# Sums over the expert groups by adding DMAs, with a fold of four matmuls and a new order of steps

## The chip, the cores and the metric

The kernel runs on one core of one Trainium2 chip. The metric is the device time of one execution in microseconds, the median of several runs. The profile is one further execution with the hardware profiler on.

## What is computed

The reference is one block of a network on x of shape 4 x 2048 x 256: a mixing layer (layer norm, time shift, a decaying weighted average along time, a spiking neuron, then a channel mix), and then a layer of 16 small experts on 8 heads of 32 channels. The change lies in the experts, whose reference is, cut to what matters:

```python
h = x @ Wm + bm
t = h.reshape(bs * L_ * H, HD)                     # H = 8 heads, HD = 32
w = softmax(t @ expert_emb); topw, topi = top_k(w, 2)
hmid = gelu(einsum('td,edi->tei', t, W1) + b1)     # E = 16 experts, I = 128
eo = einsum('tei,eio->teo', hmid, W2) + b2
sel = take_along_axis(eo, topi[:, :, None], axis=1)
comb = (sel * topw[:, :, None]).sum(axis=1)        # weighted sum over the experts
out = comb.reshape(bs, L_, d) @ Wo + bo
```

The kernel computes every expert for every token and multiplies by a weight that is zero outside the top two. Everything is float32 (the first expert matmul in fp32r with the value split in two).

## The kernel before, in words

**Chunks.** Time is cut into 16 chunks of 128 steps, for all 4 batches at once: 512 tokens. A chunk goes through four parts: `mix` (a function of that name on each engine), `channel`, `experts` (with `second` on TensorE and ScalarE) and `tail`. The four parts work on different chunks at once: the loop iteration n does mix(n), channel(n-1), experts(n-2) and tail(n-3). 13 iterations run in a loop (list `MERGED`); before it stand `FIRST`, `FILL1`, `FILL2`, behind it `DRAIN1`, `DRAIN2`, `TAIL`, written out.

**Order.** Each engine runs its own stream, and in each the steps stand in the order of these lists of labels: `run` (L81) takes the labels one by one, and an engine emits the piece of code that has this label. So a list sets how steps of different chunks interleave on TensorE, VectorE, ScalarE, GpSimd and the SP queue. Engines wait for each other by semaphores only, and each engine works its stream strictly in order.

**Labels that matter here.** Per chunk, 64 turns: `l0` to `l63` on TensorE (L1140), the first expert matmul of one pair of heads and one expert, into one of two PSUM tiles `hp`; `e0` to `e63` on ScalarE (L578), the gelu from `hp` into one of eight slots `g`. Four turns make a unit of four experts: `y0`, `y0_` to `y15`, `y15_` on TensorE (L1160), the second matmul, into PSUM tile `rp`; `c0` to `c15` on VectorE (L983), which adds the bias, multiplies by the routing weights `wbs` and writes the product into SBUF tile `cw`. `w0` to `w15` are the loads of `wbs` on the SP queue (L349, four DMAs of 128 KB a unit, double-buffered). Units come in four pairs of heads q = 0 to 3, with four groups gg of experts each; rows of a unit are four experts x 32 channels.

**Folds.** `q0` and `q1` on TensorE (`combine`, L1120) sum over the experts: a matmul with the 0/1 matrix `stack` [128, 32] adds the four row blocks, and PSUM accumulates over the four groups. Each has 4 x 4 matmuls and covers two pairs of heads, eight tiles of `cw`. `q0` stands inside the chunk after unit 7, `q1` in the next iteration. ScalarE copies the two halves out (`cb0` L585, `cb1` L590), TensorE multiplies by `Wo` (`out`, L1175), VectorE adds the bias (`z`, L990), and the statistics of z go to GpSimd (`n5`). `y0` of the next chunk may write `rp` only when z has read it.

**End of an iteration.** `wT` on TensorE transposes the routing weights, `wc` on ScalarE copies them, `ws` on the SP queue stores them (L338). `sp0` and `sp1` (L323) are 16 DMAs of 64 KB each that spread the tokens of the next chunk into `ts`, which the turns read; sp1 waits for the end of turn 63. `d2` (L868) and `mx2` (L877) on VectorE mix the input of the channel part, and mx2 waits until `ts` has landed since it overwrites its source; `r2` (weights `fwr`) and `f0` to `f3` (`fwk`) on TensorE read the result. `u` multiplies by `wo`, `ft` is a small transposition.

GpSimd has only small operations on 128 x 4 tiles in the loop: `sm0`, `sm1` and `n5`, which are powers and products for layer norms.

The two places before:

```python
for gg in range(NG):                                               # combine, L1123
    for r in range(4):
        t = te.matmul(rp[HD * r:HD * r + HD, c, :], stack[:, :], cw[:, (r // 2) * NG + gg, r % 2, :],
                      start=gg == 0, stop=gg == NG - 1)
```

## Time and profile before

| | |
|---|---|
| median of 3 runs | 2317.15 us (2316.94 to 2319.96) |
| profiled execution | 2326.23 us, its span 2324.4 us |
| granted TensorE clock, mean | 0.979 |
| TensorE (PE) busy | 2121.8 us, 91% of the span |
| weight loads (PEld) | 935.4 us, 40% |
| VectorE (DVE) | 1447.0 us, 62% |
| ScalarE (ACT) | 1483.1 us, 64% |
| GpSimd (POOL) | 138.8 us, 6% |
| DMA | 220.44 MB in 119720 packets, mean 95 GB/s |

How to read it: busy time is the union of an engine's instructions; matmuls are pipelined and overlap, so a group's count times its mean is more than its busy time. "Idle before" is time in which the engine stood still just ahead of such an instruction, with what released it. Of DMAs the profile gives the time from issue to landing. The 220 MB are the weights of the experts for VectorE above all (1024 issues of 128 KB).

### The profile page before, as it was taken

Reading aid. Unit: us, or ns where it says so; the run is one execution under the profiler, and the core shown is the slowest. Engines: PE = TensorE matmul, PEld = TensorE weight load, DVE = VectorE, ACT = ScalarE, POOL = GpSimd, SP = SyncE. Lnnn points to the kernel's source line nnn. Section 1 sums busy time; section 2 is a strip of 40 time slices with the busy share of each in tenths; the row PEclk is TensorE's granted clock in tenths of the full one; section 3 lists DMA queues with packets and bytes.
Section 4 is the critical chain, followed back from the end, with each engine's and each line's share of the span. In section 5 each row is a group of like instructions: output and inputs, shape, how many; then the busy total and the mean of one; then the engine's idle time right before and its main releaser. Section 6 shows DMA issues by size and latency. Waiting matters only on the chain. (4 is left out here: it accounts for less than half of the span.)

```text
span 2324.4 us, 32128 instructions
## 1 busy us (share of the span) xinstructions
PE 2121.8 (91%) x9824; PEld 935.4 (40%) x9824; DVE 1447.0 (62%) x1956; ACT 1483.1 (64%) x1520; POOL 138.8 (6%) x333
## 2 busy tenths in 40 slices
...
DMA packets 119720, 220.44 MB, mean 95 GB/s; under 512 B 34496, under 2 KB 64064, under 8 KB 119616
## 3 DMA queue, kind: packets, MB, share of 16 engines
q1 hardware_dynamic: 119616, 219.42, 32.7%
...
## 5 line engine op out<-in xcount | busy, mean ns | idle before, releaser
L578 ACT ACTIVATE g<-hp,b1t 128x1024 f32<-128x1024 f32 x1024 | 1093.2, 1113 | 550.1 <-PE hp L1140 528.1
L1140 PE MATMUL hp<-ts,w1s 128*128 128x512 f32 x2048 | 745.9, 469 | 52.7 <-ACT g L578 47.8
L983 DVE SCALAR_TENSOR_TENSOR cw<-rp,b2t,wbs 128x1024 f32<-128x1024 f32 x256 | 328.4, 1283 | 394.9 <-PE rp L1160 314.1
L1140 PEld LDWEIGHTS hp<-ts,w1s 128*128 128x128 f32 x2048 | 349.5, 189 | 498.4 <-ACT g L578 269.7
L1160 PE MATMUL rp<-g,w 128*32 128x512 f32 x4096 | 508.9, 602 | 24.4 <-DVE comb L990 11.9
L1049 PE MATMUL mp<-c,fwk 128*128 128x512 f32 x512 | 245.2, 603 | 9.2 <-ACT AT L502 4.9
L1089 PE MATMUL mp<-c,fwv 128*128 128x512 f32 x512 | 229.4, 592 | 1.3 <-ACT c L551 1.3
L1160 PEld LDWEIGHTS rp<-g,w 128*32 128x32 f32 x4096 | 101.3, 109 | 279.7 <-issue 241.8
L1089 PEld LDWEIGHTS mp<-c,fwv 128*128 128x128 f32 x512 | 96.8, 189 | 102.1 <-issue 97.2
L1049 PEld LDWEIGHTS mp<-c,fwk 128*128 128x128 f32 x512 | 94.4, 190 | 105.8 <-issue 80.3
L1125 PE MATMUL rp<-cw,stack 128*32 128x512 f32 x1024 | 118.2, 602 | 3.3 <-DVE cw L983 2.8
L1049 PE MATMUL mp<-s,wo 128*128 128x512 f32 x128 | 67.7, 656 | 46.1 <-DVE last_y L846 42.7
L837 DVE RECIPROCAL s<-s 128x1024 f32<-128x1024 f32 x16 | 104.7, 6544 | 0.1
L890 DVE COPY c<-last_v 128x8 f32<-128x8 f32 x16 | 2.8, 175 | 159.8 <-PE mp L1089 159.8
L551 ACT ACTIVATE c<-mp 128x1024 f32<-128x1024 f32 x64 | 65.4, 1022 | 42.1 <-PE mp L1049 41.8
L885 DVE TENSOR_TENSOR c<-c 128x1024 f32<-128x1024 f32 x64 | 78.0, 1219 | 16.3 <-ACT c L551 13.0
L877 DVE SCALAR_TENSOR_TENSOR c<-c,vecs,AT 128x512 f32<-128x512 f32 x64 | 43.8, 746 | 61.0 <-DMA ts<-c 60.9
L1049 PE MATMUL mp<-c,fwr 128*128 128x512 f32 x128 | 64.0, 627 | 12.7 <-DVE c L877 12.7
L1049 PE MATMUL mp<-s,wk 128*128 128x512 f32 x128 | 62.9, 618 | 5.2 <-DVE s L801 3.6
L801 DVE SCALAR_TENSOR_TENSOR s<-s,vecs,AT 128x512 f32<-128x512 f32 x96 | 67.2, 745 | 0.5
L1049 PE MATMUL mp<-s,wv 128*128 128x512 f32 x128 | 59.9, 593 | 2.4 <-ACT s L518 2.4
L1049 PE MATMUL mp<-c,wm 128*128 128x512 f32 x128 | 59.9, 593 | 1.8 <-ACT c L554 1.8
...
## 6 DMA issues: line engine op xcount, KB each, us to landing
wbs<-wd SPq DMA_DIRECT2D x1024, 128.0 KB, 2.6
ts<-c SPq DMA_DIRECT2D x512, 64.0 KB, 2.0
xt<-in_L_attn_x SPq DMA_DIRECT2D x16, 512.0 KB, 4.2
c<-in_L_attn_x SPq DMA_DIRECT2D x16, 512.0 KB, 4.5
xps<-c SPq DMA_DIRECT2D x16, 512.0 KB, 3.0
xpf<-xps SPq DMA_DIRECT2D x16, 512.0 KB, 4.0
out<-comb SPq DMA_DIRECT2D x16, 512.0 KB, 5.2
...
```

The lines of the kernel that those rows point to most:

```text
L551: sc.activation(kk[r], mp[:, :, :], ACT.Relu).then_inc(s["relu"], 1)
L578: sc.activation(g[:, i % GS], hp[i % 2][:, :, :], ACT.Gelu, bias=b1t[:, e:e + 1]).then_inc(s["g_ok"], 1)
L801: q.did(ve.scalar_tensor_tensor(blk(dst, k), blk(D, k), vec(m, k), before(blk(AT, k)), ALU.mult, ALU.add))
L837: q.did(ve.reciprocal(DEN, DEN))
L877: q.did(ve.scalar_tensor_tensor(blk(dst, k), blk(D2, k), vec(tm, k), before(blk(AT2, k)), ALU.mult, ALU.add))
L885: ve.tensor_tensor(kk[r], kk[r], kk[r], ALU.mult).then_inc(s["sq"], 1)
L983: ve.scalar_tensor_tensor(cw[:, u % CW], rp[:, :, :], b2t[:, gg:gg + 1], wbs[:, i], ALU.add, ALU.mult).then_inc(s["c_ok"], 1)
L1049: t = te.matmul(mp[:, m, :], w[:, k, c:c + P], rhs[:, k, :], start=k == 0, stop=k == nk - 1)
L1089: t = te.matmul(mp[:, h, :], fwv[:, k, h * P:(h + 1) * P], kk[r][:, k % 2, :], start=k == 0, stop=k == FB - 1)
L1125: t = te.matmul(rp[HD * r:HD * r + HD, c, :], stack[:, :], cw[:, (r // 2) * NG + gg, r % 2, :], start=gg == 0, stop=gg == NG - 1)
L1140: t = te.matmul(hp[i % 2][:, h, :], w1s[:, e, :], ts[:, 2 * q + h, :], start=True, stop=True)
L1160: t = te.matmul(rp[HD * j:HD * j + HD, i, :], w2[:, EG * gg + j, :], g[:, (EG * u + j) % GS, i, :], start=True, stop=True)
```

## The change

Per chunk, the sum over the four groups is no longer made by TensorE. There are four tiles `acc`, one for each pair of heads. The product of a pair's first group is written by VectorE straight into `acc` (c0, c4, c8, c12). The other twelve go into a ring of four tiles `cw` (before: eight), and for each GpSimd issues one DMA of 512 KB that adds the tile into `acc` (new steps a1 to a3, a5 to a7, a9 to a11, a13 to a15). Adds into one `acc` wait for each other's landing; ahead of each stands a one-column operation on the tile `mark`, which the adding DMA follows. A fold waits for the third add of both of its pairs and has four matmuls in place of sixteen. `q0` stands after unit 9 in place of unit 7 (Q0_AT = 44 turns). All six lists of labels but `FIRST` are new; of `MERGED` the first line is shown, the others of its lines and the other lists are left out.

```diff
@@ -26,6 +26,10 @@
 SHIFT = 3
 GS = 8
 CW = 8
+TMP = 4
+ADD = 3 * 16
+ADDS = 12
+Q0_AT, CB0_AT = 44, 43
 WB = 2
 HALF_TS = 16 * 16
 
@@ -36,46 +40,48 @@
 TAIL = "xb q1 cb1 out z n5 fz st".split()
 
 
-MERGED = """l0 w0 e0 w1 l1 e1 q1 l2 l3 cb1 out z r2 e2 xl l4 e3 e4 l5 e5 r2_ rr l6 y0 e6 f0 l7 e7 f0_ y0_ l8 g0 f1 l9 e8 c0
...
+MERGED = """l0 w0 l1 e0 xl e1 l2 l3 e2 e3 l4 l5 r2 e4 e5 r2_ l6 l7 rr f0 f0_ e6 l8 xb q1 g0 e7 s0 f1 f1_ cb1 st0 w1 out z g1
...
@@ -88,7 +94,7 @@
     assert not any(heads), heads
 
 
-START = {"fin": 1, "cm_ps": 1, "ap5": 1, "l1_ps": 33, "x_out": 16, "g_ok": 2}
+START = {"fin": 1, "cm_ps": 1, "ap5": 1, "l1_ps": 33, "x_out": 16, "g_ok": 2, "mark": 1}
 
 
 READ_OUT = {"t1": ("c_t", SHIFT, (2, 3)), "k": ("kvr", 3, (1, 1)), "v": ("kvr", 3, (2, 2)), "r": ("kvr", 3, (3, 3)),
@@ -175,6 +181,7 @@
         eps4 = sb("eps4", [P, B])
         one4 = sb("one4", [P, B])
         tick = sb("tick", [P, 3])
+        mark = sb("mark", [P, 1])
 
         stats_a, stats_f, stats_s = (sb(n, [P, B, 6]) for n in ("stats_a", "stats_f", "stats_s"))
         mv_a, mv_f, mv_s = (sb(n, [P, B, 2]) for n in ("mv_a", "mv_f", "mv_s"))
@@ -208,7 +215,8 @@
 
         ts = sb("ts", [P, H, N], F32R)
         g = sb("g", [P, GS, 2, N])
-        cw = sb("cw", [P, CW, 2, N])
+        cw = sb("cw", [P, TMP, 2, N])
+        acc = sb("acc", [P, NP, 2, N])
         wbs = sb("wbs", [P, WB, 2, N])
         comb = sb("comb", [P, KB, N])
 
@@ -223,7 +231,7 @@
         names = """w_a w_b w_c w_d prep wpre konst x_in st0 sm0 sm1 ap0 t1_ps a_t c_t d1 mix1 k_ps kvr wkv act_wkv
         u_ps f1_ps lif1 d2 mix2 r2_ps er2 fk_ps relu sq kv_ps gate
         f2_ps lif2 t4_ps y_ok xr_in xp_out xb_in pj_ps t_ok t0_ok t1_ok tl0 tl1 ts0_in ts1_in lg_ps route exps
-        wt_ps wt_ok wd_out wb0 wb1 l1_ps g_ok l2_ps c_ok cm_ps cm_ok o_ps fin st5 sm5 ap5 x_out slow"""
+        wt_ps wt_ok wd_out wb0 wb1 l1_ps g_ok l2_ps c_ok mark acc0 acc1 acc2 acc3 cm_ps cm_ok o_ps fin st5 sm5 ap5 x_out slow"""
         s = {n: sem(n) for n in names.split()}
         block = ctx.enter_context(nc.Block())
 
@@ -393,6 +401,7 @@
             def settle():
                 pool.wait_ge(s["konst"], k[0])
 
+            pool.sem_inc(s["mark"], START["mark"])
             for t in (ident, stack):
                 did(pl.memset(t[:, :], 0.0))
             did(pl.memset(half[:, :, 1:TS], 0.5))
@@ -467,7 +476,16 @@
                 yield from ()
 
             def experts(m):
-                yield from ()
+                for u in range(UNITS):
+                    q, gg = u // NG, u % NG
+                    if gg:
+                        yield f"a{u}"
+                        pool.wait_ge(s["c_ok"], m * UNITS + u + 1)
+                        if gg > 1:
+                            pool.wait_ge(s[f"acc{q}"], m * ADD + 16 * (gg - 1))
+                        pool.wait_ge(s["mark"], START["mark"] + m * ADDS + 3 * q + gg - 1)
+                        pl.tensor_tensor(mark[:, :], one4[:, 0:1], one4[:, 0:1], ALU.mult).then_inc(s["mark"], 1)
+                        pl.dma_start(acc[:, q], cw[:, (3 * q + gg - 1) % TMP], accum_op=ALU.add).then_inc(s[f"acc{q}"], 16)
 
             def tail(m):
                 yield "n5"
@@ -968,7 +986,7 @@
                 q.did(ve.tensor_tensor(wgt, hh, xx, ALU.mult))
                 q.end()
 
-            def experts(m):
+            def experts(m, first=False):
                 uses = [0] * WB
                 per = [len(range(i, UNITS, WB)) for i in range(WB)]
                 for u in range(UNITS):
@@ -977,11 +995,15 @@
                     i = u % WB
                     uses[i] += 1
                     dve.wait_ge(s[f"wb{i}"], (m * per[i] + uses[i]) * 16 * EG)
-                    if u % CW == 0:
-                        dve.wait_ge(s["cm_ps"], START["cm_ps"] + m * 2 + u // CW)
-                    gg = u % NG
-                    ve.scalar_tensor_tensor(cw[:, u % CW], rp[:, :, :], b2t[:, gg:gg + 1], wbs[:, i],
-                                            ALU.add, ALU.mult).then_inc(s["c_ok"], 1)
+                    q, gg = u // NG, u % NG
+                    j = 3 * q + gg - 1
+                    if gg == 0:
+                        dve.wait_ge(s["cm_ps"], START["cm_ps"] + m * 2 - 1 + q // 2)
+                    elif not first or j >= TMP:
+                        taken = (j - TMP) % (3 * NP)
+                        dve.wait_ge(s[f"acc{taken // 3}"], m * ADD - (ADD if j < TMP else 0) + 16 * (taken % 3 + 1))
+                    ve.scalar_tensor_tensor(cw[:, j % TMP] if gg else acc[:, q], rp[:, :, :], b2t[:, gg:gg + 1],
+                                            wbs[:, i], ALU.add, ALU.mult).then_inc(s["c_ok"], 1)
 
             def tail(m):
 
@@ -1004,7 +1026,7 @@
             prepare_a()
             run(FIRST, mix(0, first=True), prepare_b())
             run(FILL1, mix(1), channel(0, first=True))
-            run(FILL2, mix(2), channel(1), experts(0))
+            run(FILL2, mix(2), channel(1), experts(0, first=True))
             with dve.Fori(3, NCH) as n:
                 run(MERGED, mix(n), channel(n - 1), experts(n - 2), tail(n - 3))
             run(DRAIN1, channel(NCH - 1), experts(NCH - 2), tail(NCH - 3))
@@ -1119,11 +1141,13 @@
 
             def combine(m, c):
 
-                pe.wait_ge(s["c_ok"], m * UNITS + CW * c + CW)
-                for gg in range(NG):
-                    for r in range(4):
-                        t = te.matmul(rp[HD * r:HD * r + HD, c, :], stack[:, :], cw[:, (r // 2) * NG + gg, r % 2, :],
-                                      start=gg == 0, stop=gg == NG - 1)
+                for q in range(2 * c, 2 * c + 2):
+                    pe.wait_ge(s[f"acc{q}"], m * ADD + ADD)
+                if c == 0:
+                    pe.wait_ge(s["c_ok"], m * UNITS + Q0_AT // EG - 1)
+                for r in range(4):
+                    t = te.matmul(rp[HD * r:HD * r + HD, c, :], stack[:, :], acc[:, 2 * c + r // 2, r % 2, :],
+                                  start=True, stop=True)
                 t.then_inc(s["cm_ps"], 1)
 
             def experts(m):
@@ -1152,7 +1176,7 @@
                                 pe.wait_ge(s["fin"], START["fin"] + m)
                             else:
                                 pe.wait_ge(s["c_ok"], m * UNITS + u)
-                            if u == CW:
+                            if u == Q0_AT // EG - 1:
                                 pe.wait_ge(s["cm_ok"], m * 2 + 1)
                         else:
                             yield f"y{u}_"
@@ -1160,7 +1184,7 @@
                             t = te.matmul(rp[HD * j:HD * j + HD, i, :], w2[:, EG * gg + j, :],
                                           g[:, (EG * u + j) % GS, i, :], start=True, stop=True)
                     t.then_inc(s["l2_ps"], 1)
-                    if u == CW - 1:
+                    if u == Q0_AT // EG - 2:
                         yield "q0"
                         combine(m, 0)
 
```

How steps moved, at three places of the loop. Rows of registers, waits and branches are left out, so `...` marks only what else is left out.

**TensorE, from the start of a loop iteration** (`hp0`, `hp1` the turns, `stack` the fold, `fo` the matmul `out`, `fwr` and `fwk` those of the channel part, `w2` units). Before:

```order
L1140 MATMUL hp0<-ts,w1s 128x512 x2
L1140 MATMUL hp1<-ts,w1s 128x512 x2
L1125 MATMUL rp<-cw,stack 32x512 x16
...
L1175 MATMUL rp<-fo,comb 128x256 x8
L1049 MATMUL mp<-c2,fwr 128x512 x2
```

Now, where six turns stand ahead of `fwr`:

```order
L1164 MATMUL hp0<-ts,w1s 128x512 x2
L1164 MATMUL hp1<-ts,w1s 128x512 x2
...
L1071 MATMUL mp<-c2,fwr 128x512 x2
...
L1071 MATMUL mp<-c3,fwk 128x512 x4
L1164 MATMUL hp0<-ts,w1s 128x512 x2
L1149 MATMUL rp<-acc,stack 32x512 x4
L1071 MATMUL mp<-c3,fwk 128x512 x4
L1199 MATMUL rp<-fo,comb 128x256 x8
```

The second fold of a chunk has moved from behind turn 1 to behind turn 8, past both halves of `fwr` and of the first `fwk`; `out` follows it by one `fwk` step, and another one stands between `out` and the first unit.

**VectorE, the end of a loop iteration** (`s,mx` reads `u`, `fm` and `flag` the test of the spikes, `c<-AT` is d2, `c<-c,vecs,AT` is mx2). Before:

```order
L852 TENSOR_SCALAR s,mx<-mp 128x8x128
L983 SCALAR_TENSOR_TENSOR cw<-rp,b2t,wbs 128x1024
L768 TENSOR_REDUCE fm<-mp 1x1
L770 TENSOR_SCALAR flag<-fm,dirty 1x1
...
L868 TENSOR_TENSOR c<-AT 128x1024
L877 SCALAR_TENSOR_TENSOR c<-c,vecs,AT 128x512 x4
```

Now:

```order
L870 TENSOR_SCALAR s,mx<-mp 128x8x128
L786 TENSOR_REDUCE fm<-mp 1x1
L788 TENSOR_SCALAR flag<-fm,dirty 1x1
...
L886 TENSOR_TENSOR c<-AT 128x1024
L895 SCALAR_TENSOR_TENSOR c<-c,vecs,AT 128x512 x4
L1005 SCALAR_TENSOR_TENSOR cw<-rp,b2t,wbs 128x1024
```

The chunk's last product, c15, has moved behind mx2. The list for GpSimd ends with the add a14, the operations of sm1 and the add a15.

**SP queue, the end of a loop iteration.** Before:

```order
L349 DMA wbs<-wd 32x1024
L338 DMA wd<-c 128x512
L323 DMA ts<-c 32x512 x16
```

Now:

```order
L346 DMA wd<-c 128x512
L331 DMA ts<-c 32x512 x16
L357 DMA wbs<-wd 32x1024
```

The four loads of w15 have moved behind the 16 DMAs of sp1; those of w14 stand ahead of the store `wd` in both.

## Rows read from the trace of the kernel before

**Rows 1.** The page, costliest groups: busy, mean ns | idle before, releaser.

```profile
L578 ACT ACTIVATE g<-hp,b1t 128x1024 f32<-128x1024 f32 x1024 | 1093.2, 1113 | 550.1 <-PE hp L1140 528.1
...
L1125 PE MATMUL rp<-cw,stack 128*32 128x512 f32 x1024 | 118.2, 602 | 3.3 <-DVE cw L983 2.8
```

**Rows 2.** Windows, the loop: PE, PEld, DVE, ACT, POOL busy (x), clock, DMA share, GB/s.

```profile
335.00:2110.00 1775.00, 1702.84 (x8017) 760.65 (x8016) 1169.29 (x1583) 1210.20 (x1240) 103.08 (x236) 1.00 0.34 99
```

**Rows 3.** Who TensorE waited for, 335 to 2110 us: total, times, longest.

```profile
PE hp L1140 <- ACT g L578: 39.9, 78, 0.8
PE rp L1160 <- DVE comb L990: 11.4, 12, 1.3
PE mp L1049 <- DVE c L877: 6.7, 13, 1.4
```

**Rows 4.** Timeline of TensorE: start, us; a fold, and a group of eight.

```profile
1244.28 1.07 PE L1160 MATMUL rp<-g,w 128*32 128x512 f32 x8
...
1278.69 3.64 PE L1125 MATMUL rp<-cw,stack 128*32 128x512 f32 x32
```

**Rows 5.** Timeline of TensorE across an iteration's end; first a pair for scale.

```profile
1222.96 3.70 PE L1049 MATMUL mp<-s,wr 128*128 128x512 f32 x8
1226.10 1.50 PE L1140 MATMUL hp<-ts,w1s 128*128 128x512 f32 x4
...
1272.52 0.71 PE L1140 MATMUL hp<-ts,w1s 128*128 128x512 f32 x2
1273.44 1.98 PE L1049 MATMUL mp<-s,wo 128*128 128x512 f32 x4 [0.20 <-ACT c L569]
1275.36 1.92 PE L1160 MATMUL rp<-g,w 128*32 128x512 f32 x16
...
1277.43 1.19 PE L1140 MATMUL hp<-ts,w1s 128*128 128x512 f32 x4
...
1287.29 1.98 PE L1049 MATMUL mp<-c,fwr 128*128 128x512 f32 x4 [0.39 <-DVE c L877]
```

**Rows 6.** Timeline over the same end: SP queue and VectorE.

```profile
1273.67 0.38 SPq L338 DMA_DIRECT2D wd<-c  x1
...
1274.23 10.03 SPq L323 DMA_DIRECT2D ts<-c  x16
...
1284.98 3.96 SPq L349 DMA_DIRECT2D wbs<-wd  x8
1285.75 2.74 DVE L877 SCALAR_TENSOR_TENSOR c<-c,vecs,AT 128x512 f32<-128x512 f32 x4 [4.01 <-DMA ts<-c]
```

**Rows 7.** The page, DMA: queue share; issues with KB each, us to landing.

```profile
q1 hardware_dynamic: 119616, 219.42, 32.7%
...
wbs<-wd SPq DMA_DIRECT2D x1024, 128.0 KB, 2.6
...
xps<-c SPq DMA_DIRECT2D x16, 512.0 KB, 3.0
...
out<-comb SPq DMA_DIRECT2D x16, 512.0 KB, 5.2
```

**Rows 8.** Groups of GpSimd, smallest and largest operations named: mean ns.

```profile
L427 POOL TENSOR_TENSOR tiny_a<-tiny_a,nhalf 128x4 f32<-128x4 f32 x16 | 27.3, 1705 | 1.3
...
L452 POOL TENSOR_TENSOR tiny_c<-one,mv_a 128x4 f32<-128x4 f32 x16 | 4.3, 270 | 0.0
```

**Rows 9.** Timeline of VectorE and TensorE in the two drains.

```profile
2209.58 1.28 DVE L983 SCALAR_TENSOR_TENSOR cw<-rp,b2t,wbs 128x1024 f32<-128x1024 f32 x1 [1.93 <-issue]
...
2219.70 3.64 PE L1125 MATMUL rp<-cw,stack 128*32 128x512 f32 x32 [0.28 <-DVE cw L983]
...
2297.30 1.28 DVE L983 SCALAR_TENSOR_TENSOR cw<-rp,b2t,wbs 128x1024 f32<-128x1024 f32 x1 [3.40 <-PE rp L1160]
...
2305.40 1.28 DVE L983 SCALAR_TENSOR_TENSOR cw<-rp,b2t,wbs 128x1024 f32<-128x1024 f32 x1 [2.13 <-PE rp L1160]
...
2306.74 3.64 PE L1125 MATMUL rp<-cw,stack 128*32 128x512 f32 x32 [1.40 <-DVE cw L983]
```

More of the change, by code:

```diff
@@ new lines @@
+dl ap4 w8 a5 fl2 ex r_ l36 c7 y8 a6 l37 re w9 y8_ t4 ex2 e36 e37 l38 l39 pq e38 e39 l40 c8 xs y9 w10 yt e40 y9_
+nm a7 c9 a9 l41 e41 l42 pj l43 e42 e43 y l44 e44 q0 cb0 w11 l45 e45 l46 e46 y10 pj_ l47 y10_ l48 th e47 tl0 c10
+l49 e48 l50 e49 e50 l51 a10 e51 tl1 l52 w12 lg y11 y11_ l53 u c11 y12 e52 ra y12_ e53 rb l54 e54 c12 l55 l56 e55
+l57 y13 e56 l58 e57 sp0 w13 l59 w14 e58 y13_ rc rd l60 e59 l61 wT e60 e61 c13 l62 wc l63 y14 ws y14_ sp1 c14 e62
+u_ e63 y15 li y15_ ft a11 a13 fl w15 a14 sm1 d2 mx2 c15 a15""".split()
@@ L60 @@
-l45 e44 e45 pj_ l46 c9 y th l47 e46 y10 w10 tl0 y10_ e47 c10 l48 e48 w11 l49 l50 e49 tl1 l51 e50 e51 lg l52 w12
-ra y11 y11_ l53 u e52 c11 rb y12 e53 y12_ l54 l55 e54 w13 e55 sp0 c12 l56 w14 l57 e56 l58 y13 e57 l59 e58 rc l60
-y13_ e59 l61 e60 e61 rd c13 l62 wT wc l63 sm1 w15 y14 ws y14_ c14 sp1 e62 u_ e63 y15 li y15_ c15 ft fl d2 mx2""".split()
-DRAIN1 = """w0 l0 l1 q1 e0 xb e1 l2 cb1 l3 out r2 w1 z e2 e3 l4 l5 e4 e5 r2_ rr l6 y0 f0 l7 e6 e7 f0_ g0 y0_ f1 l8 l9 f1_ e8
-c0 e9 y1 l10 g1 e10 f2 f2_ g2 l11 w2 n5 l12 y1_ f3 e11 e12 c1 l13 f3_ e13 g3 l14 s0 e14 l15 e15 y2 y2_ l16 c2
@@ L76 @@
-w9 e39 l40 l41 y9 e40 e41 l42 l43 e42 y9_ l44 c9 e43 l45 e44 e45 y10 l46 l47 e46 y10_ e47 w10 l48 l49 c10 y11
-e48 e49 w11 l50 l51 y11_ e50 e51 l52 e52 c11 l53 y12 w12 l54 e53 w13 l55 y12_ e54 e55 l56 c12 l57 e56 y13 l58
-e57 l59 e58 y13_ l60 e59 c13 l61 e60 y14 e61 w14 l62 e62 l63 e63 y14_ c14 y15 y15_ w15 c15""".split()
+FILL1 = """r2 r2_ rr f0 f0_ g0 xl st0 sm0 ap0 t1 at ct d1 mxk mxv f1 mxr s0 f1_ g1 f2 s1 f2_ g2 f3 f3_ s2 g3 kv s3 kv1 kv2
+kv3 gt xf li2 ap3 k ap4 k_ ke v o dl v_ ve ft2 ex r fl2 r_ re pq t4 ex2 xs yt pj pj_ nm th tl0 tl1 lg sp0 ra rb
```

61 lines of the change are left out of this document (32 added, 29 removed).

## Prediction, made before the changed kernel ran

> **What bounds the kernel now.** I read the stages first. In the 1775 us of the 13 loop iterations (136.5 us each) TensorE is busy for 1702.84 us, 96%, at full granted clock; ScalarE has 1210, VectorE 1169 and the DMA engines a share of 0.34 [rows 2]. So time taken from TensorE shows in the end unless something fills the hole. Then who TensorE waits for there [rows 3]: 39.9 us on the gelu of the experts, 11.4 us on the sum z (VectorE L990), 6.7 us on the mix that feeds `fwr` (VectorE L877); per iteration 3.1, 0.9 and 0.5 us. ScalarE's gelu takes 1.113 us per turn [rows 1], so wherever turns stand with little other work between them, ScalarE sets the pace. Third, the timeline shows one fold, 32 records in 3.64 us, and a group of eight records of the same shape in 1.07 us [rows 4]. Last, the end of an iteration on TensorE and on the SP queue [rows 5, 6], because the change moves the end of the sum's chain into it.
>
> **The folds.** L1125 has 1024 records [rows 1], 32 per fold, so 32 folds. The new fold is four matmuls instead of 16, a group of eight records: 3.64 - 1.07 = 2.57 us less each, 32 x 2.57 = **82.2 us** less work for TensorE. The first reader of the four partial sums is now a DMA that adds into `acc`, issued by GpSimd.
>
> **What an add costs.** No row shows an adding DMA, nor one issued by GpSimd. Call A the time from the end of the VectorE operation that fills `cw` to the landing of its add. It moves 512 KB. Lower end: it costs what the fastest issue of that size does, `xps` 3.0 us [rows 7], plus the small `mark` operation, 0.27 us [rows 8], so 3.3. Upper end: the slowest of that size, `out` 5.2 us [rows 7], plus a second reading of 512 KB (1.8, below), plus GpSimd's description of it at the price of its longest operation, 1.7 us [rows 8]. The second reading is worked out from the queue: 219.42 MB took 32.7% of 2324.4 us, so 0.524 MB takes 1.8 us of all sixteen engines [rows 7]. That makes 8.7. I take 5.5: `xps` is the nearest row, since it too starts in SBUF, 3.0, plus 1.8 because the add must read what it adds to, plus 0.7 for `mark` and the description.
>
> Rule against row: the Trainium skill, Collectives: The Full Stack (The bandwidth ceiling), says that an adding transfer is slow for its two source reads, not for the addition, and gets about half of a copy's rate. No run here shows it yet. The skill's DMA: Bandwidth & Descriptors (Anatomy of one DMA, SWDGE) instead fits a GpSimd DMA by 2.0 us plus bytes over 436 GB/s, which is an estimate of 3.2 us for this size, and would put the sum at the case "fast adds" below.
>
> **Traffic.** The adds are 192 x 1.8 = 349 us of all engines, 15% of the span, or 30% if each counts twice; the share goes from 33% to between 48 and 63% [rows 7]. That is room enough, so I cost it at nothing by itself. If it did delay the landing of `ts` at the iteration's end, each microsecond would cost 13.
>
> **The end of an iteration, which pays.** Let L be the end of turn 63 on TensorE, 1272.52 + 0.71 [rows 5]. In the new order TensorE then does y14 (1.85, as y15), half of `wo` (1275.36 - 1273.44 = 1.92), y15 and the transposition (1277.43 - 1275.36 = 2.07), then turns 0 to 5, the first two in 1.26 and four at ScalarE's 1.11: it is ready for `fwr` at L + 11.6. The SP queue issues 16 `ts` DMAs for 10.03 us, and VectorE's L877 started 1285.75 - 1274.23 = 11.5 us after the first [rows 6]. `wT` now stands before turn 62, so they start at about L + 0.5 (before it was L + 1.0, 0.56 behind the `wd` issue). L877 starts at L + 12.0 and `fwr` 1.54 later, 1287.29 - 1285.75 [rows 5, 6]: L + 13.5. A wait of 1.9 us in place of 0.5: 13 x 1.4 = **18 us** lost.
>
> c15, the last product of the chunk, used to stand before L877 and the loads of its weights ahead of `ts`. Now c15 stands behind L877, and w15 behind the 16 `ts` DMAs. w15 begins 10.75 us after them (1284.98 - 1274.23), takes half of 3.96 to issue and 2.6 to land [rows 6, 7]: L + 15.8. c15 takes 1.28 [rows 9]: L + 17.1. The last add lands at L + 22.6. TensorE meets fold 1 after `fwr` (8 records, 3.14 to the next start, 1226.10 - 1222.96 [rows 5]), turns 6 and 7 (1.26), `fwk` (3.14) and turn 8 (0.6): L + 21.7. So 0.9 us of wait, 13 x 0.9 = **12 us** lost. Behind that wait on TensorE stand `out` and y0, so z and gelus 8 on also come later; that is the same delay, counted once.
>
> The two halves of `fwk` that now stand between `out` and y0 (3.14 us) cover z, so the 11.4 us of [rows 3] go: **-11.4**.
>
> **Fold 0** waits for the third add of its second pair, issued after c7, and TensorE reaches it two units later; a unit is 136.5 / 16 = 8.5 us, so 17 us against at most two adds in chain, 11 us. Cost 0; the cover is gone at A = 8. The ring of four `cw` tiles asks c to wait for the add four earlier, at least four units back: 0. GpSimd is 103 us busy of 1775 [rows 2]; n5 stands before a1 and sm1 between a14 and a15, while c15 is over 10 us away: 0.
>
> **The drains.** There the units come 4.7 us apart, closer than A, and three adds in chain end 3A after c13 (unless c15 sets it). Tail: c13 ends at 2297.30 + 1.28 = 2298.6 [rows 9], so 2315.1, against a fold that began at 2306.74: **+8.4**. Second to last chunk: 2209.58 + 1.28 + 16.5 = 2227.4 against 2219.70 [rows 9], 7.7 later, of which up to two gelus (2 x 1.11) moved ahead of it take something off; I take **+6**.
>
> **Sum:** -82.2 + 18 + 12 - 11.4 + 6 + 8.4 = -49.2 us. The profiled execution took 2326.2 us (span 2324.4), so 2277.0 there; the median of the runs is 9.1 us lower, so 2317.15 - 49.2 = **2268 us**. Each microsecond of A costs 13 + 3 + 3 = 19 us.
>
> **Rivals.**
> *Fast adds* (A = 3.3, no second reading). Fold 1 does not wait (-12), the tail is 3.2 and the drain about 2: -82.2 + 18 - 11.4 + 2 + 3.2 = -70.4, 2247 us. For it: `xps` at 3.0 [rows 7]. Against: an add must read two places.
> *ScalarE takes the room.* Fold 0 moves into turns 38 to 50, where TensorE already waits on gelus [rows 3]; its 13 x 2.57 = 33 us could come back as more of the 39.9. Then 2301 us. For it: gelus alone are 64 x 1.11 = 71 us per iteration. Against: ScalarE is 68% busy [rows 2].
> *Slow adds* (the other side). If reading the addend, reading the sum and writing each cost an `xps`, A is 9 to 10. Place: fold 1 of each iteration, then both drains. The point from which it decides is -49.2 / 19 = 2.6 above 5.5, A = 8.1; at A = 10 it is -49.2 + 19 x 4.5 = +36, 2353 us. For it: the add is one chain c15, GpSimd, DMA, TensorE with nothing to hide it but the 4.6 us between L + 17.1 and L + 21.7; and no row shows such a DMA. Against: at 5.5 there is little to pay.
> *The change does less than it says* (the fold of four stays near 3.64 because the adds wait, or gains and waits cancel): 2317. Against: eight records of that shape took 1.07 [rows 4].
>
> **How the numbers follow.** Forecast 0.38, fast adds 0.18, ScalarE 0.15, slow adds 0.21, cancelled 0.08. A measurement of this kernel tells 0.2% (4.6 us) from no change. Faster: 0.38 + 0.18 + 0.15 and a little of the last case, 0.73. Same: 0.06. Slower: 0.21. The range's low end is fast adds with half of the 39.9 us of gelu waits gone by the new order, 2247 - 20 = 2227, taken as 2230. Its high end is A at its upper bound, 2268 + 19 x 3.2 = 2329, taken as 2330; what is left out is mostly the slow case beyond it.
>
> **What would show it.** Right: L1125's successor at 1.07 us per group of eight, about 30 us busy in all; `acc<-cw` landing such that A is near 5.5; TensorE waiting on the add before fold 1 about 1 us per iteration and on L877's successor about 2; no wait on z; VectorE's wait for `wbs` before c15; iterations of 136.5 - 5.1 + 1.4 = 132.8 us; a tail of about 8 us between c15 and the last fold. Wrong: a fold 1 wait of over 5 us in each iteration (slow adds); gelu waits up from 39.9 to above 60 (ScalarE); `ts` landing later beside a13 and a14.

## The result and the profile after

The changed kernel takes **2468.1 us** (median; 2458.1 to 2469.9) against 2318.6 us for the kernel before in the same session (2316.9 to 2320.9): ratio 1.063, 95% interval 1.061 to 1.066. It is 6.3% slower, where 2.1% faster was forecast, and outside the range. Its profiled execution has a span of 2465.9 us, 141.5 more than before.

From its page: costliest groups (busy, mean ns | idle before, releaser), the queues (packets, MB, share of all engines), and issues with KB and us to landing.

```profile
L596 ACT ACTIVATE g<-hp,b1t 128x1024 f32<-128x1024 f32 x1024 | 1082.8, 1116 | 510.0 <-PE hp L1164 447.6
...
L488 POOL DMA_DIRECT2D acc<-cw x192 | 170.7, 889 | 41.1 <-issue 36.4
...
q1 hardware_dynamic: 119616, 219.42, 31.9%
q0 software_dynamic: 27648, 100.68, 21.8%
...
wbs<-wd SPq DMA_DIRECT2D x1024, 128.0 KB, 2.7
acc<-cw POOLq DMA_DIRECT2D x192, 512.0 KB, 5.5
...
xps<-c SPq DMA_DIRECT2D x16, 512.0 KB, 5.4
```

Against [rows 1, 7]: gelu is the same, the new queue takes 21.8% of all engines' time, and stores of 512 KB land later (`xps` 5.4 for 3.0). An add takes 0.218 x 2465.9 / 192 = 2.8 us of all sixteen engines (I had 1.8, or 3.6 if it counts twice).

Who TensorE waited for over the whole execution, and the loop's window, to set beside [rows 2, 3]:

```profile
PE hp L1164 <- ACT g L596: 86.5, 219, 1.6
PE mp L1071 <- DVE c L895: 57.9, 16, 6.8
...
PE rp L1184 <- DVE cw L1005: 32.2, 20, 2.9
PE rp L1149 <- DMA acc<-cw: 24.3, 3, 10.2
```

```profile
335.00:2210.00 1875.00, 1714.94 (x7358) 741.54 (x7356) 1163.43 (x1572) 1193.04 (x1235) 318.71 (x546) 0.97 0.56 137
```

Over the whole execution the kernel before has 47.8 us on gelus (93 times) and 12.7 on the mix. TensorE waits for z once in place of 13 times (0.5 us for 11.9). A fold waits for an add three times only, all in the two drains (8.7, 5.4, 10.2 us). This window of the loop has a DMA share of 0.56 for 0.34 and a mean granted clock of 0.97 for 1.00.

**Where the time sits.** The mix at an iteration's end (L877, now L895) is a good marker: its first record after 325 us and the one 13 iterations later cut the span in three. For the changed kernel these are the two lines of VectorE's timeline:

```profile
331.56 2.74 DVE L895 SCALAR_TENSOR_TENSOR c<-c,vecs,AT 128x512 f32<-128x512 f32 x4 [8.63 <-DMA ts<-c]
...
2208.45 2.74 DVE L895 SCALAR_TENSOR_TENSOR c<-c,vecs,AT 128x512 f32<-128x512 f32 x4 [0.23 <-DVE c L886]
```

Read in the same way for the kernels that the argument rests on (us; "per iteration" is the second column over 13; "after" is span less marker):

| kernel | 13 iterations | per iteration | after |
|---|---|---|---|
| before | 1769.5 | 136.1 | 222.7 |
| changed | 1876.9 | 144.4 | 257.5 |
| e1, no adds, new order | 1813.1 | 139.5 | 222.0 |
| e2, adds of 32 columns | 1813.8 | 139.5 | 229.3 |
| e8, copies for adds | 1826.2 | 140.5 | 231.2 |
| e13, last pair small | 1860.1 | 143.1 | 237.9 |
| e14, last pair whole | 1850.3 | 142.3 | 242.3 |
| e15, small in drains | 1874.4 | 144.2 | 229.7 |
| e16, e1 with folds of 16 | 1863.8 | 143.4 | 232.2 |
| e3, new order, TensorE sums | 1889.0 | 145.3 | 238.4 |
| e5, old order, no adds | 1785.8 | 137.4 | 216.2 |
| e9, e5 with folds of 16 | 1769.5 | 136.1 | 223.2 |
| e12, e7 without adds | 1816.7 | 139.7 | 221.0 |

So the change lost 107 us in the loop (8.3 per iteration) and 35 behind it.

**The end of an iteration.** TensorE, then SP, of the changed kernel; compare [rows 5, 6].

```profile
1042.43 1.98 PE L1071 MATMUL mp<-s,wo 128*128 128x512 f32 x4
1044.35 1.92 PE L1184 MATMUL rp<-g,w 128*32 128x512 f32 x16
1046.20 0.27 PE L1089 MATMUL mp<-ident,mx 128*1 128x128 f32 x1
1046.43 1.19 PE L1164 MATMUL hp<-ts,w1s 128*128 128x512 f32 x4
1048.36 0.73 PE L1164 MATMUL hp<-ts,w1s 128*128 128x512 f32 x2 [0.74 <-ACT g L596]
1049.37 0.73 PE L1164 MATMUL hp<-ts,w1s 128*128 128x512 f32 x2 [0.28 <-ACT g L596]
1050.38 0.73 PE L1164 MATMUL hp<-ts,w1s 128*128 128x512 f32 x2 [0.28 <-ACT g L596]
1051.38 0.73 PE L1164 MATMUL hp<-ts,w1s 128*128 128x512 f32 x2 [0.28 <-ACT g L596]
1055.71 5.39 PE L1071 MATMUL mp<-c,fwr 128*128 128x512 f32 x8 [3.59 <-DVE c L895]
...
1066.48 1.06 PE L1149 MATMUL rp<-acc,stack 128*32 128x512 f32 x8
```

```profile
1020.30 12.53 SPq L331 DMA_DIRECT2D ts<-c  x16
1033.09 3.92 SPq L357 DMA_DIRECT2D wbs<-wd  x8
...
1037.97 12.58 SPq L331 DMA_DIRECT2D ts<-c  x16
```

Four turns stand alone at ScalarE's pace, `fwr` then waits 3.59 us, and its eight records take 5.39 us for 3.70 of such a group [rows 5]. The fold of four takes 1.06 us with no wait. Each burst of 16 `ts` DMAs takes 12.5 us to issue for 10.03 [rows 6].

What the mix itself waited for, on VectorE in the same iteration (L886 is d2, L895 the mix):

```profile
1052.71 1.23 DVE L886 TENSOR_TENSOR c<-AT 128x1024 f32<-128x1024 f32 x1 [3.60 <-issue]
1054.16 2.74 DVE L895 SCALAR_TENSOR_TENSOR c<-c,vecs,AT 128x512 f32<-128x512 f32 x4 [0.23 <-DVE c L886]
```

It starts 1054.16 - 1037.97 = 16.2 us after the first DMA of the second burst, where [rows 6] have 11.5, and it does not wait for `ts`: in 12 of the 13 iterations it follows d2 at once. d2 stands behind the test of the spikes, a value that VectorE reads into a register and branches on, and ahead of d2 VectorE is idle for 40.1 us in 13 times with no wait that the profile shows. In the kernel before the mix still waited for `ts` after all that (60.9 us in 15 times).

### The profile page after: what moved, and what is told of

Its sections match the earlier page's. It is cut to its first block and busy times, and to the rows that moved or that the text cites. A ratio compares the mean times of both kernels' runs of the same rounds, so it can differ in the third digit from the quotient of the medians.

```text
span 2465.9 us, 31602 instructions
## 1 busy us (share of the span) xinstructions
PE 2133.2 (87%) x9056; PEld 918.4 (37%) x9056; DVE 1446.7 (59%) x1956; ACT 1467.6 (60%) x1518; POOL 398.9 (16%) x717
## 3 DMA queue, kind: packets, MB, share of 16 engines
q0 software_dynamic: 27648, 100.68, 21.8%
## 5 line engine op out<-in xcount | busy, mean ns | idle before, releaser
L1184 PE MATMUL rp<-g,w 128*32 128x512 f32 x4096 | 532.5, 625 | 47.4 <-DVE cw L1005 32.2
L1005 DVE SCALAR_TENSOR_TENSOR cw<-rp,b2t,wbs 128x1024 f32<-128x1024 f32 x192 | 246.3, 1283 | 415.8 <-PE rp L1184 334.8
L487 POOL TENSOR_TENSOR mark<-one 128x1 f32<-128x1 f32 x192 | 103.9, 541 | 1610.8 <-DVE cw L1005 1305.3
L1184 PEld LDWEIGHTS rp<-g,w 128*32 128x32 f32 x4096 | 101.9, 111 | 302.3 <-issue 229.7
L569 ACT ACTIVATE c<-mp 128x1024 f32<-128x1024 f32 x64 | 65.6, 1025 | 190.9 <-PE mp L1071 190.9
L488 POOL DMA_DIRECT2D acc<-cw x192 | 170.7, 889 | 41.1 <-issue 36.4
L1071 PE MATMUL mp<-c,fwr 128*128 128x512 f32 x128 | 91.9, 882 | 57.9 <-DVE c L895 57.9
L1005 DVE SCALAR_TENSOR_TENSOR acc<-rp,b2t,wbs 128x1024 f32<-128x1024 f32 x64 | 81.8, 1278 | 62.8 <-PE rp L1184 51.0
L558 ACT ACTIVATE c<-mp 128x1024 f32<-128x1024 f32 x16 | 16.4, 1026 | 154.8 <-PE mp L1071 154.8
L1071 PE MATMUL mp<-s,wo 128*128 128x512 f32 x128 | 70.9, 685 | 33.4 <-DVE last_y L864 33.4
L1012 DVE TENSOR_TENSOR comb<-rp,bo_b 128x1024 f32<-128x1024 f32 x16 | 19.6, 1225 | 101.3 <-PE rp L1199 101.3
L1071 PEld LDWEIGHTS mp<-c,fwr 128*128 128x128 f32 x128 | 34.9, 287 | 107.2 <-issue 93.8
```

Source lines behind the costliest of these rows:

```text
L487: pl.tensor_tensor(mark[:, :], one4[:, 0:1], one4[:, 0:1], ALU.mult).then_inc(s["mark"], 1)
L488: pl.dma_start(acc[:, q], cw[:, (3 * q + gg - 1) % TMP], accum_op=ALU.add).then_inc(s[f"acc{q}"], 16)
L569: sc.activation(kk[r], mp[:, :, :], ACT.Relu).then_inc(s["relu"], 1)
L1005: ve.scalar_tensor_tensor(cw[:, j % TMP] if gg else acc[:, q], rp[:, :, :], b2t[:, gg:gg + 1], wbs[:, i], ALU.add, ALU.mult).then_inc(s["c ...
L1071: t = te.matmul(mp[:, m, :], w[:, k, c:c + P], rhs[:, k, :], start=k == 0, stop=k == nk - 1)
L1184: t = te.matmul(rp[HD * j:HD * j + HD, i, :], w2[:, EG * gg + j, :], g[:, (EG * u + j) % GS, i, :], start=True, stop=True)
```

## The experiments

Each group of kernels was measured beside the kernel before, whose median was 2318.6 to 2321.2 us. "e5" and the like are the labels' short names. Only e3, e4, e6 and e7 compute the full result; the others leave out sums over the groups.

**The new order without the adds' traffic (e1, e2), and with TensorE's old sum (e3).**

```diff
-pl.dma_start(acc[:, q], cw[...], accum_op=ALU.add).then_inc(s[f"acc{q}"], 16)
+pool.sem_inc(s[f"acc{q}"], 16)                                       # e1
+pl.dma_start(acc[:, q, :, 0:32], cw[..., 0:32], accum_op=ALU.add)... # e2
```

e3 takes the six new lists, but for `q0`, which goes back behind unit 7, and keeps the fold of 16 matmuls and the ring of eight.

> The changed kernel with every adding DMA left out (the sums then hold only the first group of each pair); GpSimd raises the semaphore at once. Order, folds of four and everything else as in the change. Theory T (the DMAs' traffic holds up the SP queue and so wbs, ts and c15, and TensorE's waits then lower its clock): 2260 to 2300 us, 16 ts DMAs issued in about 10 us again, granted clock 0.97 or more. Rival O (the new order is what costs, whatever the DMAs do): stays above 2400 us. Rival L (the landing time A of an add in the chain to fold 1): also near 2280, so it is told from T by the next run.

> The changed kernel with each add cut to 32 of 512 columns, 32 KB in place of 512 KB (the rest of each sum is left out). The chain of waits, GpSimd's issue and the landing's fixed part stay, the traffic is a sixteenth. Theory T: like e1 within 15 us, 2270 to 2310. Rival L: stays within 30 us of the change's 2468, as the landing of a small add would still be over 3 us. Rival O: above 2400.

> The new lists, but TensorE folds all groups (32 folds of 16 matmuls from eight cw tiles) as before, no DMA adds; fold 0 stands after unit 7 again since only eight tiles fit. It computes everything. Theory T: the order alone costs little, 2310 to 2360 us (0 to +2%). Rival O: 2420 to 2500 us, most of the +150.

Measured: e1 **2370.8** (ratio 1.022, 1.021 to 1.024), e2 2375.9 (1.024, 1.023 to 1.026), e3 **2456.6** (1.058, 1.056 to 1.060). With no add at all and 82 us less matmul work the new order is 51 us slower than before. Issue, waits and the latency of small adds (landing 3.7 us) cost about 5; the size of the transfers costs 92 more. e1 and e2 fell between the theories T and O, so part of the loss is traffic and part is order; e3, 137 us over before, is what O expected. Its first fold, back behind unit 7, is not free in this order: TensorE waits 14.8 us in 16 times for ScalarE's copy of it (`comb`), and e16 below, with that fold behind unit 9, is 28 us faster.

**One part of the order back (e4).** c15 and the loads w15 return to their old places in the loop, all else as changed.

```diff
-y14 ws y14_ sp1 c14 e62 u_ e63 y15 li y15_ ft a11 a13 fl w15 a14 sm1 d2 mx2 c15 a15
+y14 w15 ws y14_ sp1 c14 e62 u_ e63 y15 li y15_ c15 ft a11 a13 fl a14 sm1 d2 mx2 a15
```

> The changed kernel with c15 ahead of ft and fl again and w15 ahead of ws and sp1, in the loop only. If the late c15 behind the ts landing were what costs (a fold 1 wait), this gains 30 us or more, under 2440. Theory T: fold 1 does not wait in the loop now, so within 15 us of 2468, or a little worse since the loads of w15 delay ts by 2 us (13 x 2 = 26 us at most).

Measured: **2524.5** (1.088, 1.087 to 1.090), worse than the change by 56. The loads stand ahead of the `ts` burst again, the burst and the mix come later, and TensorE's wait ahead of `fwr` is 117.4 us in 16 times, for 57.9 in the change. So c15's late place was not what cost, and the earlier loads cost more than the 26 us at most that I had allowed.

**The old order (e5 to e7).** e5 is the kernel before with the short folds and the DMAs left out; e6 has all adds, with `q0` behind unit 9 and the second fold and `out` behind `fwr`; e7 has adds for units 1 to 3 and 5 to 7 only, its first fold of four matmuls behind unit 9, its second of 16 in the old place.

```diff
-MERGED = (the list of the change)
+MERGED = (the list of before, with a1 ... behind c1 ...)   # e5, e6, e7
-Q0_AT, CB0_AT = 44, 43
+Q0_AT, CB0_AT = 36, 35                                     # e5
```

> The lists of before (fold 0 after unit 7, fold 1 behind turn 1, c15 ahead of the test of the spikes), with folds of four and the adding DMAs left out (the sums hold the first group only). If the new order is what the first runs say (e3 +137 us over before, e1 +51 with folds of four), undoing it gives 2319 - 82 = 2237 us, range 2225 to 2260. If instead the short folds bring little in the old order, since ScalarE takes the room: 2280 or more.

> All twelve adds, in the lists of before with the fewest moves: fold 0 after unit 9, fold 1 and out behind fwr in the loop, c15 and w15 where they were. Theory H (fold 1 and out were TensorE's work in the hole in which it awaits L877; with them moved behind, it idles there about 7 us per iteration, and the traffic of the adds costs about 90 us): 2237 + 90 + 90 = 2400 to 2440 us, with a wait before fwr of 5 us or more per iteration. Rival: the hole does not matter and only other parts of the new order did: about 2237 + 97 = 2335 us.

> Adds for the first two pairs of heads only (six per chunk, after c1 to c7), fold 0 of four matmuls after unit 9; fold 1 of sixteen matmuls at its old place; otherwise the lists of before; complete computation. Theory: the hole at the iteration's end keeps its filling, the traffic falls in the middle of the iteration, away from the ts DMAs. -41 us from 16 short folds, and a part of 0 to 45 us of traffic: 2280 to 2320 us. Rival (traffic of adds costs wherever it stands, in proportion to bytes): 2319 - 41 + 48 = 2326 us or more.

Measured: e5 **2334.9** (1.006, 1.004 to 1.009), e6 2591.6 (1.118, 1.115 to 1.120), e7 2381.2 (1.027, 1.025 to 1.029). e5 is the plainest test of my first term: 82 us less matmul work, no step moved, and the kernel is 15 us slower. e6 was some 150 us over my 2400 to 2440: the wait ahead of `fwr` came as expected (107.0 us in 15 times), but TensorE also waited 65.3 us in 20 times for products (`cw`) and 31.6 in four for adds, and the granted clock was 0.92 in the loop. e7 was over both of its theories; e12 below says why. TensorE of e5 around the first fold's place, then around the second's:

```profile
1099.89 1.06 PE L1113 MATMUL rp<-acc,stack 128*32 128x512 f32 x8
1100.89 0.27 PE L1081 MATMUL mp<-ident,mx 128*1 128x128 f32 x1
1104.02 0.73 PE L1128 MATMUL hp<-ts,w1s 128*128 128x512 f32 x2 [2.86 <-ACT g L560]
1104.68 3.61 PE L1148 MATMUL rp<-g,w 128*32 128x512 f32 x16
```

```profile
1015.54 1.07 PE L1113 MATMUL rp<-acc,stack 128*32 128x512 f32 x8 [0.28 <-POOLq L452]
...
1023.93 1.98 PE L1035 MATMUL mp<-c,fwr 128*128 128x512 f32 x4 [2.74 <-DVE c L859]
```

The first fold had filled a hole in which TensorE waits on a gelu; the second one the hole before `fwr`. Each hole now shows as a wait of 2.7 to 2.9 us, about the size of the fold's saving (2.57).

**The holes filled again (e9 to e11).** e5 with each fold's four matmuls issued four times: both folds, the first alone, the second alone. The extra matmuls compute nothing new.

```diff
+for _ in range(4 if c in (0, 1) else 1):   # e9; (0,) in e10, (1,) in e11
     for r in range(4):
         t = te.matmul(rp[...], stack[:, :], acc[...], start=True, stop=True)
```

> e5 (old order, no DMAs) with the four matmuls of each fold repeated four times, so TensorE does sixteen again, to no purpose: 82 us of matmuls added to the 2335 us kernel. Theory F (the folds of before were filling: fold 0 in a hole that waits for gelus, fold 1 in a hole that waits for the ts landing; without them TensorE idles and its clock falls to half for a stretch): the time falls or stays, 2310 to 2335 us. Rival (something else in e5 costs, as the waits on the acc semaphores or on the cw ring, and the short folds do save 82): 2335 + 82 = 2417 us.

> As e9, but only fold 0 has its sixteen matmuls. Theory F: no longer than e5, and the wait of up to 2.9 us for a gelu behind fold 0 is gone; 2315 to 2340 us. If fold 0 were on the path: 2335 + 41 = 2376.

> As e9, but only fold 1 has its sixteen matmuls. Theory F: no longer than e5, the wait ahead of fwr falls from 2.7 to about 0.4 us; 2315 to 2340 us. If fold 1 were on the path: 2376.

Measured: e9 **2325.5** (1.003, 1.001 to 1.004), e10 2332.5 (1.005, 1.004 to 1.007), e11 2345.6 (1.011, 1.009 to 1.013). Adding 82 us of useless work made e5 9 us faster. The 7 us that e9 still has over before are what else e5 changed; TensorE's folds wait 6.6 us in 16 times for GpSimd's semaphore there. e11 came out 6 us above its range, though its wait ahead of `fwr` went as expected. The waits of TensorE, of e9 first and then of e5:

```profile
PE hp L1129 <- ACT g L560: 47.2, 92, 1.8
...
PE mp L1035 <- DVE c L859: 9.8, 14, 5.1
```

```profile
PE hp L1128 <- ACT g L560: 80.9, 92, 2.9
...
PE mp L1035 <- DVE c L859: 42.1, 15, 5.1
```

With the first fold alone filled these are 47.2 and 44.0, with the second alone 81.0 and 8.9. So each fold had its own hole: the 13 x 2.57 = 33 us that one saves come back as 32 to 35 us of its own wait. The rest of e5's loss goes with the granted clock (mean over the span 0.968, in e9 0.984), and all of it lies in the loop: e5 is 16 us longer there than e9 and 7 us shorter behind it. Behind the wait at 1101 us a unit takes 3.61 us for 1.92, and the clock of that stretch is in this row of the windows of e5, beside the stretch that follows:

```profile
1104.00:1109.00 5.00, 4.98 (x21) 1.56 (x22) 1.58 (x7) 2.47 (x4) 0.00 (x0) 0.66 0.01 2
1109.00:1115.00 6.00, 5.66 (x35) 2.92 (x34) 5.68 (x6) 5.16 (x6) 0.00 (x0) 1.00 0.33 87
```

**The adds and the place of the first fold (e8, e12).** e8 is the change with plain copies of the same tiles, so the sums over the groups are missing. e12 is e7 with its DMAs left out.

```diff
-pl.dma_start(acc[:, q], cw[...], accum_op=ALU.add)
+pl.dma_start(acc[:, q], cw[...])                    # e8
-pl.dma_start(cw[:, NG * q], cw[:, u], accum_op=ALU.add).then_inc(...)
+pool.sem_inc(s[f"acc{q}"], 16)                      # e12
```

> The changed kernel with the DMAs as plain copies of the same 512 KB (no addition: each tile overwrites the sum). If the second reading is what an add costs above a copy, landing falls from 5.5 us to 3 to 4 and the time by 20 to 60 us, 2410 to 2450. If it is GpSimd's way of issuing and the bytes alone: landing over 5 us and within 15 us of 2468.

> e7 (adds for the first two pairs only) with its six DMAs per chunk left out: what is left is the short fold 0 after unit 9 in the old order. If the traffic of 96 adds is what made e7 2381, this is 2310 to 2345 (e1 against the change says 97 us for 192 adds, so 48 for 96). If moving fold 0 by two units costs by itself (it leaves the hole at turn 36 empty): 2360 or more.

Measured: e8 **2389.0** (1.030, 1.028 to 1.032), e12 2375.9 (1.024, 1.022 to 1.026). A copy lands in 4.6 us and takes 1.6 us of the sixteen engines; GpSimd needs 0.59 us for its issue (0.89 for an add). Copies cost 18 us over e1, the addition itself 79 more; e8 fell below both of its theories. In e7 the 96 adds cost only about 5: none stands beside a `ts` burst, and both bursts of an iteration still take 10.0 to 10.1 us. The other 57 are there without any add: 27 of them e11 has too, with the short first fold in its old place. What differs most between e11 and e12 is that fold, two units later, and the other 30 are put down to it.

**Where the adds' traffic hurts (e13 to e15), and the new order filled (e16).** Adds of 32 columns for the last pair of each chunk (e13), for the other three pairs (e14), for the two drains (e15). e16 is e1 with the folds filled as in e9.

```diff
+hi = 32 if q == 3 else N                             # e13; e14 the reverse
+hi = 32 if isinstance(m, int) and m > 0 else N       # e15: drains only
+pl.dma_start(acc[:, q, :, 0:hi], cw[..., 0:hi], accum_op=ALU.add)
```

> The changed kernel with the three adds of each chunk's last pair cut to 32 of 512 columns; the other nine stay whole. It leaves out most of those three sums. The changed kernel takes 2468, the one with all adds cut 2376. Theory 'place': the traffic costs because the last pair's adds run beside the 16 ts DMAs at the iteration's end, so the time falls most of the way, to 2385 to 2405. Theory 'amount': each full add costs about the same wherever it stands, 92 / 192 = 0.48 us, so a quarter of the adds gives back 23 us: 2440 to 2455.

> The converse: only the last pair's three adds of a chunk are whole, the other nine are cut to 32 of 512 columns, so most of nine sums in twelve is left out. Theory 'place': most of the 92 us stay, 2440 to 2460. Theory 'amount': 2376 + 23 = 2395 to 2405.

> The changed kernel with the adds of the last two chunks (24 of 192, in the two drains) cut to 32 columns, which leaves out most of those sums; in the loop all are whole. By the traces the 97 us between the kernel without adds and the changed one are 53 in the loop (iterations of 144.0 against 140.0) and 44 outside it. If those 44 are the drains' folds waiting for adds (8.7, 5.4 and 10.2 us) and the slower work around them, this gives 2425 to 2440. If they come from the fill or the clock everywhere, 2455 to 2465.

> The new order without any add (2371), each fold's four matmuls repeated four times, so TensorE's work is that of the old fold; it leaves out the sum over the groups. In the old order the same filling made the kernel 9 us faster. Theory 'filler': here too, 2350 to 2370, so the new order alone holds the loss. Theory 'on the path': in the new order the folds stand where TensorE is the bound, and the 82 us of work come back for the most part, 2420 to 2450, near the 2457 of the new order with TensorE's own folds of 16.

Measured: e13 **2425.3** (1.043, 1.040 to 1.047), e14 **2429.9** (1.047, 1.046 to 1.049), e15 2437.2 (1.051, 1.049 to 1.053), e16 **2428.7** (1.047, 1.045 to 1.049). Neither theory of e13 and e14 held. The last pair's quarter of the adds costs 43 to 54 us, the other three quarters 38 to 49: an even price would give 23 and 69. The traces show two mechanisms. With the last pair whole (e14) the wait ahead of `fwr` is 77.3 us and `cw` is not among TensorE's seven largest waits; with it small (e13) `fwr` has 39.0, but `cw` 33.4 in 20 times. The second is VectorE waiting for `wbs` (idle time ahead of L1005 until that DMA, us and times; the changed kernel first, then e1):

```profile
  DMA wbs<-wd: 75.6, 21
```

```profile
  DMA wbs<-wd: 23.8, 16
```

Those loads stand behind the first `ts` burst on SP. The windows of the changed kernel over its two bursts, and of e1 over its two (the DMA share is the second last column):

```profile
1020.30:1033.00 12.70, 11.45 (x54) 4.05 (x50) 11.55 (x17) 10.12 (x10) 1.07 (x2) 0.87 0.82 178
1038.00:1050.60 12.60, 10.38 (x46) 3.25 (x47) 4.26 (x9) 4.68 (x6) 4.61 (x13) 0.86 0.82 185
```

```profile
995.00:1005.00 10.00, 8.75 (x50) 2.95 (x42) 8.97 (x12) 8.79 (x9) 0.49 (x1) 1.00 0.50 121
1011.60:1021.60 10.00, 8.72 (x47) 3.00 (x39) 3.39 (x8) 5.16 (x6) 2.65 (x10) 1.00 0.46 119
```

Without adds a burst takes 10.0 us at a share of 0.46 to 0.50; with adds of 512 KB beside it 12.5 at 0.82. Which burst is slow follows the adds. These are the two bursts of one iteration of e13, whose second has only the small adds beside it, and then of e14, where it is the first:

```profile
1011.26 12.39 SPq L331 DMA_DIRECT2D ts<-c  x16
...
1028.57 10.04 SPq L331 DMA_DIRECT2D ts<-c  x16
```

```profile
1008.00 10.07 SPq L331 DMA_DIRECT2D ts<-c  x16
...
1024.23 12.67 SPq L331 DMA_DIRECT2D ts<-c  x16
```

The price is not simply the sum of the two. Over the loop e13 is 46 us longer than e2, e14 37, and the change, with both, 63. A late first burst delays `wbs`, so c13 and all that follows it on TensorE and VectorE; a late second one delays `ts`. In the change the first delay reaches the mix by way of d2 and covers most of the second, as the rows of VectorE above show, while in e14 the mix waits for `ts` (36.8 us in 14 times). That two bursts at 2.5 us each come to about the 144.4 - 139.5 = 4.9 us of an iteration is therefore no account of it. e15 shows the drains: 28 us of the 35 behind the marker go with 24 adds. (Its expectation split the adds' 97 us into 53 in the loop and 44 outside it; by the marker it is 64 and 35.)

e16 missed the filler theory and met the other: filling adds 58 us to e1, where it took 9 from e5. In the new order most of the folds' work stands on the path.

## Why the prediction was wrong

Its sum had three blocks. The runs give a price for each, from before through e16 (order, folds filled) and e1 (short folds) to the change. The first block also holds the rest of the edit without the adds, which cost 7 us in the old order (e9):

| block | forecast | measured |
|---|---|---|
| new order (`fwr` +18, z -11.4) | +7 | +108 (e16 less before) |
| shorter folds | -82 | -58 (e1 less e16) |
| adds (fold 1 +12, drains +14.4, traffic 0) | +26 | +97 (change less e1) |

These are the windows of the loop, from marker to marker, of before, e16, e1 and the change:

```profile
332.26:2101.75 1769.49, 1698.74 (x8010) 759.44 (x8002) 1166.22 (x1573) 1208.20 (x1238) 101.87 (x234) 1.00 0.34 99
```

```profile
328.36:2192.17 1863.81, 1744.84 (x7982) 756.12 (x7982) 1165.63 (x1573) 1195.49 (x1235) 181.46 (x390) 0.99 0.33 94
```

```profile
331.53:2144.63 1813.10, 1690.25 (x7358) 737.77 (x7358) 1165.14 (x1573) 1192.54 (x1236) 179.96 (x390) 0.98 0.35 96
```

```profile
331.56:2208.45 1876.89, 1716.75 (x7358) 742.32 (x7358) 1165.23 (x1573) 1193.04 (x1235) 318.71 (x546) 0.96 0.56 137
```

Length less TensorE's busy time is its idle time. In the loop the order costs 48 us of idle time and 46 of longer busy time for the same matmuls; the short folds take off 55 of busy time and add 4 of idle time; the adds cost 37 of idle time and 26 of longer busy time, again for the same matmuls.

**"The folds", -82.2.** The work went, as counted: 1.06 us for a group of eight. The step that failed is "time taken from TensorE shows in the end unless something fills the hole", read off a busy share of 96% [rows 2]. The folds were the filling. In the old order nothing of the 82 us arrives (e5, and its reversal in e9 to e11); in the new order 58 do. For the old order I had the mechanism as a rival, "ScalarE takes the room", for the first fold only, with a chance of 0.15 and against it the 68% of ScalarE: again a mean share against a local wait. Its sign, gelu waits above 60 us, came in the changed kernel too (73.0 in the loop), but not by the short folds: e1 has 73.3 and e16, with the folds filled, 73.1. There the order made them.

**"The end of an iteration, which pays", +18.** Without adds the times were nearly right: in e1 the mix starts 1023.92 - 1011.64 = 12.3 us after the burst (I had 11.5), with `fwr` 1.55 later, and the wait ahead of `fwr` grew by 28 us in the loop of e16, from 5.3 to 33.0, for 18. In the change the step that puts L877 at 11.5 us after the first `ts` DMA failed: it is 16.2, and the mix waits for d2 behind the test of the spikes, which my path to `fwr` did not hold. Two costs had no term. The four turns at ScalarE's pace are in my path at 1.11 us each, but only as time until `fwr`, as if the pace cost nothing. They run at 1.0 us each where a pair amid other work adds 0.48 (1.19 for four records, 0.71 for two), about 2 us per iteration, and TensorE's waits for gelus grew by 33 us in the loop, from 39.9 to 73.1. And I left out what follows the wait. These rows are windows of e1 over the turns, the wait, `fwr`, and the stretch behind it:

```profile
1016.00:1022.50 6.50, 4.95 (x21) 1.94 (x13) 1.96 (x8) 4.72 (x5) 1.60 (x4) 1.00 0.45 108
1022.50:1025.50 3.00, 0.24 (x2) 0.04 (x1) 1.99 (x4) 1.42 (x2) 0.00 (x0) 0.78 0.64 184
1025.50:1032.00 6.50, 6.50 (x10) 2.88 (x11) 2.44 (x3) 0.00 (x0) 0.19 (x1) 0.57 0.30 87
1032.00:1040.00 8.00, 7.63 (x26) 3.21 (x25) 2.02 (x4) 4.53 (x5) 0.00 (x0) 1.00 0.65 194
```

After the sparse turns and the wait, TensorE's granted clock falls to 0.57, mostly its 1.2 GHz level, and `fwr` takes 6.44 us for 3.70. Over the loop the records of `fwr` are busy for 50.0 us before, 70.7 in e16, 72.2 in e1 and 74.7 in the change: 21 to 25 us. So of the 94 us that the order costs in the loop, gelus are 33, the mix 28, z takes off 11, and `fwr` at the lower clock is 21. The other 25 us of longer busy time, and 10 us behind the marker, were not isolated. In the old order the move of the first fold is put at some 30 us (e12 over e11).

**z, -11.4.** It went as forecast: the wait is gone in the loop of e16, e1 and the change.

**A, 5.5.** Nearly right in sum: an add lands 5.5 us after its issue (4.5 to 8.5), and 0.7 us pass from the end of the product to the issue, so A is about 6.2. In its parts that was luck. The copy of the same tile (e8) lands in 4.6 us where I had 3.0, and reading twice adds 0.9 where I had 1.8; the two misses nearly cancel. "Fold 1", priced at +12, never waited in the loop: from `fwr` to the fold TensorE needs 1066.48 - 1055.71 = 10.8 us where I had 8.2. The drains were under-priced: 35 us in all against 14.4. The waits of their second folds are 8.7 and 10.2 us, near the 6 and 8.4 of the forecast, but the first fold of the last chunk waits too (5.4), which I had put at 0 from units 8.5 us apart, as they are only in the loop. Against e1, 26 of the 35 us are idle time of TensorE and 9 are longer busy time, at a granted clock of 0.90 behind the marker for 0.97.

**"Traffic", 0.** The step that failed is "that is room enough", once more a mean share (0.56 in the loop) against a burst (0.82). The delay of `ts` that I had in mind is there, 2.5 us a burst, with an amount that I put at 0. With it came one that no term held, `wbs` behind the first burst (TensorE's wait for `cw` in the loop is 29.3 us, in e1 0.8).

The Trainium skill, Collectives: The Full Stack (The bandwidth ceiling), holds that an adding transfer is slow for its two source reads. The traces agree in kind: an add takes 2.8 us of the engines for the 1.6 of a copy of the same tile (e8), a ratio of 1.7, while landing grows only from 4.6 to 5.5. By the Trainium skill, DMA: Bandwidth & Descriptors (Anatomy of one DMA), a GpSimd DMA of this size is an estimate of 3.2 us. The fastest copy landed in 2.9, but the median was 4.6 beside the kernel's other traffic.

The rival with the right sign, slow adds, had its turning point at A = 8.1. The kernel came out slower at A near 6, by mechanisms it did not hold.
